# Holding the places of a shared half tile with each expert, and waiting for its scatter when the outputs are written

### What does this kernel compute?

```python
x = x + attention(layernorm(x))            # 16 heads of 16, causal
h = layernorm(x)
probs = softmax(h @ gate_w.T)              # 2048 tokens x 64 experts
topk_w, topk_idx = top_k(probs, 8)
combine = one_hot_sum(topk_idx, topk_w)    # weight of each token in each expert
for e in range(64):                        # the part in which the change acts
    g = h @ w13[e][:128].T
    u = h @ w13[e][128:].T
    out += combine[:, e] * ((silu(g) * u) @ w2[e].T)
x = x + out
```

### What does the change do?

The places of all three tiles are now copied into the expert's own `tok` (three columns), in one copy. The copy into the shared `tok_two` is made one expert later, just ahead of the write of `osb_two`, and the wait for the earlier indirect DMA out of `osb_two` and `tok_two` stands there. The number of copies on VectorE stays the same.

```diff
-        tok = [sb(f"tok{i}", [P, 2], i32) for i in range(4)]
+        tok = [sb(f"tok{i}", [P, CAPT], i32) for i in range(4)]
...
                     if n >= 4:
                         dve.wait_ge(sent[k], earlier_sends(q))
-                        if k % 2 == 0:
-                            dve.wait_ge(sent_two[k // 2], q * 16)
-                    places, rest_places = xt[k][:, 0:2, :].bitcast(i16), xt[k][half(k), 2, :].bitcast(i16)
-                    dve.tensor_copy(tok[k][:, :], places[:, :, bass.ds(e + IXC, 1)].rearrange("p j o -> p (j o)"))
-                    dve.tensor_copy(tok_two[k // 2][half(k), :], rest_places[:, bass.ds(e + IXC, 1)])
+                    dve.tensor_copy(tok[k][:, :],
+                                    xt[k][:, :, :].bitcast(i16)[:, :, bass.ds(e + IXC, 1)].rearrange("p j o -> p (j o)"))
                     dve.tensor_copy(wgt[k][:, :], xt[k][:, :, bass.ds(e + PRC, 1)].rearrange("p j o -> p (j o)"))\
                         .then_inc(tw_ready, 1)
                 if n > 0:
                     kk = (k - 1) % 4
                     dve.wait_ge(tw_ready, e)
+                    if n > 4 and kk % 2 == 0:
+                        dve.wait_ge(sent_two[kk // 2], before(q, k)[0] * 16)
+                    dve.tensor_copy(tok_two[kk // 2][half(kk), :], tok[kk][half(kk), 2:3])
                     dve.wait_ge(ob_ps, e)
                     dve.tensor_scalar(osb_two[kk // 2][half(kk), :], ps_ob[kk % 2][half(kk), 0:D],
                                       wgt[kk][half(kk), 2:3], None, ALU.mult).then_inc(ob_out, 1)
```

### What did one profiled run look like?

One profiled execution on the slowest core, in us unless ns is written; L12 is line 12 of the kernel. 1 busy time (PEld: TensorE's weight loads), 2 busy tenths in 40 slices (PEclk: granted clock), 3 DMA queues, 4 the chain that ended last, 5 costly groups with the idle time before them and its releaser, 6 DMA issues.

```text
span 630.2 us, 13457 instructions
## 1 busy us (share of the span) xinstructions
PE 453.1 (72%) x3577; PEld 415.2 (66%) x3577; DVE 467.1 (74%) x1334; ACT 379.1 (60%) x1159; POOL 332.4 (53%) x305
## 2 busy tenths in 40 slices
PE   2486989798888888650688998999999999960000
PEld 1475878587776767530688998899898888950000
DVE  5346687887888786757568888888898888942877
ACT  2256778777777878620566776777777777730000
POOL 4230000017777736477776787877877788770000
PEclk9869889998989998985698999999999999985555
DMA  8898989898767555353898988898898889846995
GB/s 275 320 350 333 367 305 364 311 339 266 272 215 268 208 196 201 97 222 143 268 318 253 296 283 258 287 288 290 287 303 274 279 275 286 259 129 243 396 349 216
DMA packets 67394, 171.56 MB, mean 272 GB/s; under 512 B 12405, under 2 KB 30229, under 8 KB 65312
## 3 DMA queue, kind: packets, MB, share of 16 engines
q1 hardware_dynamic: 51440, 131.28, 62.5%
q0 software_dynamic: 15920, 39.88, 16.6%
HBM read 91.75 MB, written 83.68 MB: 278 GB/s over the span
## 4 chain that ended last, share of the span: by engine, by line
issue 19%; POOL 15%; DMA 13%; DVE 9%; PE 5%; ACT 3%; POOLq 1%; DVEq 1%; SPq 0%; ACTq 0%
POOL pairs L466 9%; DMA pairs<-osb_two,tok_two 6%; POOL routed L458 4%; DMA rows<-pairs 4%; DMA xall<-pairs 2%; ACT pr L821 2%; POOL pairs L473 2%; PE bank L553 1%; DVE xlo L1172 1%; PE bank L703 1%; DVE nm L1031 1%; DVE osb_two L1210 1%; DVE rows L1235 1%; ACT osb L904 1%; DVE hT L1191 0%
## 5 line engine op out<-in xcount | busy, mean ns | idle before, releaser
L458 POOL DMA_INDIRECT routed<-rows,slots x128 | 125.5, 980 | 158.0 <-DMA routed<-pad_rows 101.3
L466 POOL DMA_INDIRECT pairs<-osb,tok x128 | 152.4, 1191 | 48.0 <-issue 41.2
L821 ACT ACTIVATE pr<-bank,nm 128x256 f32<-128x256 f32 (+1 forms) x256 | 104.1, 418 | 59.1 <-DVE nm L1031 58.2
L703 PE MATMUL bank<-xhi,whi 128*128 128x320 f32 x256 | 85.3, 333 | 0.0
L713 PE MATMUL bank<-cst,xt 128*128 128x128 f32 x384 | 54.6, 279 | 38.2 <-DMA xt<-routed 19.6
L703 PE MATMUL bank<-xhi,wlo 128*128 128x320 f32 x256 | 80.0, 313 | 0.0
L703 PE MATMUL bank<-xlo,whi 128*128 128x320 f32 x256 | 80.0, 312 | 0.0
L1031 DVE TENSOR_REDUCE nm<-bank 128x2 f32<-128x512 f32 x64 | 44.1, 689 | 47.1 <-PE bank L572 46.3
L713 PEld LDWEIGHTS bank<-cst,xt 128*128 128x128 f32 x384 | 43.2, 143 | 43.3 <-DVE xlo L1172 20.3
L1172 DVE TENSOR_TENSOR xlo<-bank,xhi 128x320 fp32r<-128x320 f32 x128 | 56.4, 479 | 10.3 <-ACT xhi L875 9.3
L898 ACT CAST hhi<-hT 128x320 fp32r<-128x320 f32 x64 | 29.5, 460 | 57.2 <-DVE hT L1191 56.9
(11 more groups left out here) (172 smaller groups left out, 1285.7 us busy)
## 6 DMA issues: line engine op xcount, KB each, us to landing
routed<-pad_rows SPq DMA_DIRECT2D x32, 880.0 KB, 7.9
wexp<-experts_dram SPq DMA_DIRECT2D x65, 384.0 KB, 3.2
xt<-routed SPq DMA_DIRECT2D x64, 352.0 KB
q_stack<-parts SPq DMA_DIRECT2D x64, 128.0 KB
k_stack<-parts SPq DMA_DIRECT2D x32, 256.0 KB
xall<-pairs SPq DMA_DIRECT2D x8, 1024.0 KB, 6.7
rows<-pairs SPq DMA_DIRECT2D x8, 1024.0 KB, 7.5
xt<-routed SPq DMA_DIRECT2D x64, 88.0 KB
```

Of the source, the lines that this page charges most:

```text
L458: pool.indirect_dma_start(out=routed, out_offset=bass.IndirectOffsetOnAxis(ap=slots[:, t, k:k + 1], axis=0), in_=rows[:, t, :], in_offset= ...
L466: pool.indirect_dma_start(out=pairs, out_offset=bass.IndirectOffsetOnAxis(ap=tok[k][:, j:j + 1], axis=0), in_=osb[k][:, j, :], in_offset=N ...
L703: last = pe.matmul(dst, a, b, start=(c == i == j == 0), stop=(c == chunks - 1 and i == 1))
L821: last = act.activation(dst[s % 2][:, h, :], src[:, h * n:(h + 1) * n], ACT.Exp, bias=nm[:, s % 2, maxima + h:maxima + h + 1], scale=1.0, ...
```

### How fast was the old version?

| what | before |
|---|---|
| median of three runs | 629.2 us |
| the profiled execution's own time | 632.01 us |
| its span in the trace | 630.2 us |
| VectorE (DVE) busy | 467.1 us (74%) |
| TensorE (PE) busy | 453.1 us (72%) |
| ScalarE (ACT) busy | 379.1 us (60%) |
| GpSimd (POOL) busy | 332.4 us (53%) |
| queue of the indirect DMAs, share of 16 DMA engines | 16.6% |
| queue of the plain DMAs, share of 16 DMA engines | 62.5% |

### Did it help?

Faster: a run takes 3.6% less time than it did.

With the change the kernel took 608.56 us (median of 4 runs, 607.37 to 609.85), beside 629.33 us (626.85 to 630.42) for the kernel before in the same sessions. The ratio is 0.9641, 95% interval 0.9596 to 0.9687: 3.6% or 20.8 us faster. All ratios here compare undisturbed runs alone, those within 1.5% of the fastest run of their kernel. The profiled execution's span went from 630.2 to 605.6 us.

The account below looks back on a forecast made before the run. The prediction took VectorE and GpSimd to share the expert stage's limit, with at most about 6.8 us of GpSimd's starving winnable. It counted on a little over half: 629.2 - 3.7 = 625.5 us, range 620 to 630 us.

Parts of the forecast that it names:

- the old wait would vanish: Expert stage, VectorE: its 28.9 us in 19 waits for the shared half tile's DMA would go, with GpSimd's schedule unchanged.
- The copies by themselves: VectorE's copies of places: none is added, and the small one, 0.08 us on the chain, only changes its place.
- GpSimd's idle time for others only 6.8 us: Between 330 and 545 us GpSimd waits 5.6 us for ScalarE and 1.2 us for VectorE; at most about 6.8 us winnable.
- the same limit again: VectorE, running ahead, would be stopped at the new wait or the expert's own outputs, so 28.9 us isn't the gain.
- all idle time marked "issue" (43.8 us): GpSimd's remaining idle time between 330 and 545 us, 35.6 and 8.2 us, was read as its own issuing.
- the landing of 4.54 us: The shared half tile's DMA takes 4.54 us to land, and GpSimd issues other DMAs meanwhile.
- the wait also held up loads and outputs behind it: Expert stage: the next experts' loads and outputs would no longer be held up behind VectorE's old wait; no separate size.
- The way to slower: Denser VectorE slows GpSimd's descriptor work or loads: 0.03 us on some 160 indirect DMAs, about 631 us; slower by over 0.5%: 0.12.

### Why was the prediction wrong?

The kernel became 20.8 us faster (629.33 to 608.56 us) where 3.7 us and a range of 620 to 630 us were forecast.

- The main cause of the gain is the distance of the wait. VectorE works through its queue in order, and there it stopped for the landing of the indirect DMA out of the shared half tile, 28.9 us in 215 us of the expert stage; behind it TensorE's transposes for the next experts waited 18.0 us for VectorE's subtractions. One expert later the DMA has landed: 0.7 us. With the wait alone put back the changed kernel took 629.89 us, a ratio of 0.9975 to before; with the old wait kept in its line but four shared buffers instead of two it took 611.54 us. The first shows that the wait made the difference and not the copies, the second that its distance did and not its line.
- Right: that the old wait would vanish because an expert of about 3.9 us is longer than its longest stop of 3.6 us. The copies by themselves brought and cost nothing clear of the noise.
- Wrong, and the step that failed: "With GpSimd's idle time for others only 6.8 us, VectorE would run ahead until it meets the same limit again". VectorE met no such limit: it waited 0.7 us at the new place and 1.7 us for the expert's own outputs. The step took all idle time marked "issue" (43.8 us), which only says that the trace shows no wait, and all recorded busy time of GpSimd for work that can't be shortened. But most records of its indirect DMAs were 0.98 us long with a gap of 0.30 us, which makes 5 x 1.28 = 6.4 us for two experts, while it took 239.7 / 31 = 7.73 us for them. Of the 1.3 us between, about 1.1 us were single records drawn out to as much as 2.07 us. After the change it took 6.97 us for two experts and issued 155 DMAs in the 215 us in which it had issued 138.
- What set the pace instead was a loop with GpSimd in it, but not its capacity: from VectorE's wait through two experts to the outputs, through GpSimd's sending to the landing, and to the wait for the same buffer, 15.02 us for four experts (3.76 us each, against TensorE's own 3.49). Drawn-out records weren't the limit either: with the wait alone put back the mean record was as short as after the change (1093 and 1107 ns; 1215 ns before), and the time was that of the kernel before. A wait one expert later takes about one expert out of the loop; as an estimate from these figures 15.02 - 3.76 = 11.3 us are left, less than TensorE's 4 x 3.49 = 14.0 us. So TensorE's work became the limit, with 30.00 of 30.00 us busy. The prediction had both ends, the 28.9 us and the landing of 4.54 us, and didn't go round the loop.
- That the wait also held up loads and outputs behind it was right: with the old wait put just behind the signal that frees them the kernel took 623.57 us, a ratio of 0.9874 (0.9790 to 0.9958), about a third of the gain by the medians.
- The way to slower, GpSimd's issuing or the loads slowed down by a denser VectorE, didn't happen: the mean of GpSimd's records fell from 1215 to 1107 ns while the DMA engines' share rose from 0.91 to 0.96 in the stretch at 450 us. (Its price was also mis-added: 160 x 0.03 = 4.8 us against a gain of 3.7 us gives 630.3 us, not 631.) That VectorE's work draws GpSimd's records out is seen in the traces, as the last section tells, but in sum it lengthened them by less after the change (15.4 us) than before (29.1 us).

The Trainium skill's "DMA: Bandwidth & Descriptors", section "Anatomy of one DMA", says that a DMA's semaphore rises only once its last byte is confirmed in the target memory, and that this completion makes most of a fixed cost of about 2 us. The trace agrees in size for the DMAs out of the expert's own outputs, 2.3 us in the median from issue to landing in both kernels, but not for those out of the shared half tile: the landing in the loop took 4.5 us, and with the wait alone put back the median of these was 4.4 us. What makes them longer isn't shown.

### What carries over to other kernels?

When a busy engine stops for a buffer's release, go round the whole loop from that wait to the next wait for the same buffer, and divide by the work in it; if that is longer than any engine's own work, more distance (a later wait or more buffers) gives the difference, here 3.9 to 3.5 us an expert. A DMA-issuing engine that is always "busy" or "issuing" isn't shown to be full: compare its shortest records and gaps with the pace it is asked for, and look at what other engines do during its long ones. Put the wait for a shared buffer at the write of that buffer, not at the first line that prepares it.

### What did the runs show of the hardware?

GpSimd's indirect DMAs are recorded with an almost constant gap of 0.30 us and a length of 0.98 us at the least, but up to 2.07 us in the kernel before. In the kernel after, in the middle of the stage, one in five was 1.49 us long and the gap the same:

```profile
447.15 0.98 POOL L473 DMA_INDIRECT pairs<-osb_two,tok_two  x1 [0.30 <-issue]
448.44 1.49 POOL L466 DMA_INDIRECT pairs<-osb,tok  x1 [0.30 <-issue]
450.24 0.99 POOL L466 DMA_INDIRECT pairs<-osb,tok  x1 [0.30 <-issue]
451.53 0.98 POOL L466 DMA_INDIRECT pairs<-osb,tok  x1 [0.30 <-issue]
452.82 1.01 POOL L466 DMA_INDIRECT pairs<-osb,tok  x1 [0.30 <-issue]
454.13 0.99 POOL L473 DMA_INDIRECT pairs<-osb_two,tok_two  x1 [0.30 <-issue]
```

From one DMA out of the shared half tile to the next it is 6.98 us, the time of two experts on TensorE. So GpSimd shows no gap here either, although TensorE sets the pace.

What the long records have in common is VectorE's work at that time. Here is one in the kernel before:

```profile
454.14 0.94 DVE L1177 TENSOR_TENSOR wlo<-wexp,whi 128x768 fp32r<-128x768 f32 x1
454.33 2.02 POOL L466 DMA_INDIRECT pairs<-osb,tok  x1 [0.30 <-issue]
455.01 0.47 DVE L1195 TENSOR_TENSOR hlo<-hT,hhi 128x320 fp32r<-128x320 f32 x1
```

In the traces of all six kernels, between 330 and 545 us, each of the 195 records over 1.1 us ended 0.45 to 0.47 or 0.85 to 0.90 us after the end of the subtraction that writes `hlo`; and each of the 177 records that started 0.05 to 0.70 us after the start of the subtraction that writes `wlo`, just ahead of it, was that long. What the records had beyond 0.985 us adds up to 29.1 us in the kernel before and 15.4 us in the kernel after, which issued more. That points to VectorE's subtractions as what draws the records out, and not to GpSimd waiting for outputs: with the shared tile sent one expert later the record at 463.02 us was 2.02 us long, though the values that the next DMA sends were written by 458.33 us. No run changed the subtractions alone, so the mechanism stays open.
